# A fused kernel on 8 cores: statistics of the first norm taken from rows, the split of wo moved off GpSimd, squares of the second norm summed on PE

**Profiler page.** One profiled execution on the slowest core, in us unless ns is written; L12 is line 12 of the kernel. 1 busy time (PEld: TensorE's weight loads), 2 busy tenths in 40 slices (PEclk: granted clock), 3 DMA queues, 4 the chain that ended last, 5 costly groups with the idle time before them and its releaser, 6 DMA issues.

```text
span 245.8 us, 5478 instructions; the slowest of 8 cores (242.2 to 245.8 us)
## 1 busy us (share of the span) xinstructions
PE 187.7 (76%) x2310; PEld 137.5 (56%) x2310; DVE 179.5 (73%) x302; ACT 114.3 (47%) x149; POOL 93.5 (38%) x99
## 2 busy tenths in 40 slices
PE   0097686496545089999999889677997997897894
PEld 0031664256423057777788744333677977875794
DVE  3869999949869999533165796983358678887974
ACT  2258966367933691111110678539729630341500
POOL 0478497053230003774340699172136202210100
PEclk9999589559965569999999999997999999999999
DMA  6979940000000000694993000008930000000022
GB/s 115 284 209 304 293 150 3 0 3 4 5 0 0 0 3 0 165 265 95 244 237 84 3 2 1 3 2 288 312 120 3 0 3 0 4 27 0 29 84 80
DMA packets 13374, 21.04 MB, mean 86 GB/s; under 512 B 3595, under 2 KB 12430, under 8 KB 12558
## 3 DMA queue, kind: packets, MB, share of 16 engines
q1 hardware_dynamic: 13350, 20.70, 30.3%
HBM read 16.88 MB, written 1.31 MB: 74 GB/s over the span
## 4 chain that ended last, share of the span: by engine, by line
PE 39%; DVE 29%; ACT 10%; issue 10%; POOL 5%; DMA 5%; SPq 1%; DVEq 0%; POOLq 0%; ACTq 0%
PE psum L540 4%; PE psum L541 4%; PE psum L542 4%; DMA qs<-rt 4%; ACT rawkv L995 3%; DVE prod L1378 3%; POOL raw L1160 2%; PE psum L784 2%; PE psum L783 2%; PE psum L728 2%; PE psum L730 2%; PE psum L729 2%; DVE lw L1274 2%; PE psum L429 2%; PE psum L447 2%
## 5 line engine op out<-in xcount | busy, mean ns | idle before, releaser
L540 PE MATMUL psum<-x,wqk 128*128 128x320 f16 x80 | 24.6, 308 | 7.5 <-DVE x L1410 7.5
L541 PE MATMUL psum<-x,wqk 128*128 128x320 f16 x80 | 24.6, 308 | 0.0
L542 PE MATMUL psum<-x,wqk 128*128 128x320 f16 x80 | 24.6, 308 | 0.0
L728 PE MATMUL psum<-x,wo 128*128 128x160 f16 x104 | 21.8, 233 | 1.5 <-DVE h L1593 1.5
L730 PE MATMUL psum<-x,wo 128*128 128x160 f16 x104 | 21.8, 233 | 0.0
L729 PE MATMUL psum<-x,wo 128*128 128x160 f16 x104 | 21.8, 233 | 0.0
L1150 POOL TENSOR_TENSOR att<-prod 128x320 f32<-128x320 f32 x5 | 8.4, 1679 | 31.5 <-DVE prod L1437 31.5
L783 PE MATMUL psum<-x,wqk 128*128 128x160 f16 x128 | 18.4, 233 | 0.0
L784 PE MATMUL psum<-x,wqk 128*128 128x160 f16 x128 | 18.4, 233 | 0.0
L973 ACT ACTIVATE rt<-att 128x640 f16<-128x640 f32 x5 | 3.7, 737 | 31.2 <-POOL att L1151 26.8
L1130 POOL TENSOR_TENSOR wo<-lw,wo 128x1024 f32<-128x1024 f32 x5 | 12.9, 2586 | 13.6 <-ACT lw L871 13.6
(11 more groups left out here) (267 smaller groups left out, 608.1 us busy)
## 6 DMA issues: line engine op xcount, KB each, us to landing
raw<-in_wq SPq DMA_DIRECT2D x1, 4096.0 KB, 18.5
raw<-in_wo SPq DMA_DIRECT2D x4, 1024.0 KB, 8.3
raw<-in_wf SPq DMA_DIRECT2D x1, 4096.0 KB, 16.0
qs<-rt SPq DMA_DIRECT2D x24, 80.0 KB, 4.7
out<-h SPq DMA_DIRECT2D x8, 160.0 KB, 1.9
rawkv<-in_wk SPq DMA_DIRECT2D x1, 1024.0 KB, 10.3
rawkv<-in_wv SPq DMA_DIRECT2D x1, 1024.0 KB, 12.9
grid<-in_grid SPq DMA_DIRECT2D x1, 840.0 KB
```

The source lines that it names most:

```text
L540: mm(out, w_hi(k), x[:, 0, k, :], start=(k == 0), stop=False)
L541: mm(out, w_hi(k), x[:, 1, k, :], start=False, stop=False)
L542: last = mm(out, w_lo(k), x[:, 0, k, :], start=False, stop=(k == KB - 1))
L728: mm(ps[:, 0:TB], wo[:, 0, k, c], x[:, 0, k, :], start=(k == 0), stop=False)
```

**Old kernel.**

| | before |
|---|---|
| median of 3 runs | 246.27 us (246.14 to 247.72) |
| the profiled execution's own time | 247.8 us |
| its span on the slowest core | 245.8 us (all cores 242.2 to 245.8) |
| PE busy | 187.7 us, 76% |
| VectorE (DVE) busy | 179.5 us, 73% |
| ScalarE (ACT) busy | 114.3 us, 47% |
| GpSimd (POOL) busy | 93.5 us, 38% |
| chain that ended last | PE 39%, DVE 29%, ACT 10%, issue 10%, POOL 5%, DMA 5% |

**Task.**

```python
def layernorm(h): return (h - mean(h)) / sqrt(var(h) + 1e-5)         # over 1024 channels
# tok: the kernel of a diagonal state space model, 128 heads x 64 modes, 1024 steps
dtA = A * exp(log_dt)[:, None]
V = exp(dtA[:, :, None] * arange(1024))
tok = 2 * einsum('chn,hnl->chl', Cc, V).real                         # (16, 128, 1024)
h = concatenate([tok, txt], axis=1)                                  # (16, 160, 1024)
# attn: 32 query heads, 8 key heads of width 32, rotary embedding, causal
x = layernorm(h)
xq, xk, xv = rope(x @ Wq), rope(x @ Wk), x @ Wv
h = h + softmax(causal(xq @ xk.T / sqrt(32))) @ xv @ Wo
# ffn: one bit weights, scales by 8 experts
x = layernorm(h)
routing = softmax(x @ gate_w.T)
h = h + (x * (routing @ in_scale)) @ sign(weight).T * (routing @ out_scale) + bias
```

**Patch.** The norm of the tokens is taken from the rows before they are turned. VectorE makes the mean and the sums of squared deviations of each row by `bn_stats`; PE averages them over the 32 rows of a token with the matrix `row_avg`; the rows are centred and scaled in place, turned a second time into banks of their own (`turned_pair`), and split from there (`high_x`, `low_x`). All 128 tokens go through this as one group of 32 columns by 128 partitions. The texts get their own norm, with sums and products on GpSimd between the amplitudes of the token kernels. h itself is still turned and copied for the residual. The first product (`qk_product(4)`) waits for all of the split, for the texts and for the low part of wk, and takes its low weights last. In the split of wo the scaling and the four subtractions of GpSimd go to ScalarE (its scale operand) and VectorE, which now makes eight low parts, some after the fourth group's normalisation; wf is loaded in four parts behind them. The squares of the experts' scales are summed from a table spread over 128 partitions. In the second norm the squares go to PE as they are, eight products with `avg`, in place of VectorE's reduction and two products. The gate's weights are padded to 32 columns, and its products go to four strips of 32 rows, folded by the product that turns the logits. The diff, cut to its core:

```diff
-            sp.wait_ge(lo_o, 4)
-            sp.wait_ge(lo_pool, 4)
-            sp.dma_start(raw[:, :, :], D["wf"]).then_inc(ld_f, 16)
+            for k in range(0, KB, 2):
+                sp.wait_ge(lo_o, k + 2)
+                sp.dma_start(raw[:, k:k + 2, :], D["wf"][:, k:k + 2, :]).then_inc(ld_f, 16)
...
                 sp.dma_start(experts[r:r + EXPERTS], D["we"]).then_inc(ld_e, 16)
+            sp.wait_ge(normed, 6)
+            sp.dma_start(wg[:, :, :], D["wg"]).then_inc(ld_g, 16)
...
+            def turned_rows(out, rows, semaphore):
+                for n in range(4):
+                    for odd in range(2):
+                        pick = ident[:, :].rearrange("p (h o n) -> p h o n", h=4, o=2)[:, :, odd, :]
+                        last = mm(out[64 * odd:64 * odd + 64, 64 * n:64 * n + 64].rearrange("p (h n) -> p h n", h=4),
+                                  rows[:, 64 * n:64 * n + 64], pick, start=True, stop=True)
+                if semaphore is not None:
+                    last.then_inc(semaphore, 1)
...
+            def turned_pair(u):
+
+                ps, f = bank(f"x{u}")
+                pe.wait_ge(normed_rows, u + 1)
+                for q in range(2):
+                    turned_rows(ps[:, 256 * q:256 * q + 256], rows_normed[:, 2 * u + q, :], f if q else None)
+
+            def variance_of_texts():
+
+                pe.wait_ge(g_ready, GROUPS)
+                pe.wait_ge(text_square_sum, 1)
+                mm(ms[:, 192:256], avg[:, :], text_tree[:, 0, :], start=True, stop=True).then_inc(text_var, 1)
+
+            def means_of_rows():
+
+                pe.wait_ge(ld_r, 16)
+                pe.wait_ge(text_scaled, 1)
+                pe.wait_ge(row_stats, LCHUNKS)
+                for e in range(2):
+                    last = mm(row_first, row_avg[:, :], stats[:, :, :, e, 1], start=(e == 0), stop=(e == 1))
+                last.then_inc(row_means, 1)
+
+            def variances_of_rows():
+
+                pe.wait_ge(row_spread, 1)
+                for e in range(2):
+                    last = mm(row_second, row_avg[:, :], row_dev[:, :, :, e], start=(e == 0), stop=(e == 1))
+                last.then_inc(row_vars, 1)
...
+            pe.wait_ge(diag_ready, 2)
+            pe.wait_ge(text_sum, 1)
+            mm(psum[:, 6, 256:320], avg[:, :], text_tree[:, 0, :], start=True, stop=True)
             total(2, 0, 3, psum[:, 6, :])
+            angles(9)
             turned(0)
-            angles(9)
-            turned(1)
             angles(10)
             kernels(2)
+            kernels(3)
+            turned(1)
             angles(11)
-            kernels(3)
+            kernels(4)
             turned(2)
+            kernels(5)
             turned(3)
-            for q in range(4, LCHUNKS):
-                kernels(q)
-                if 5 <= q < LCHUNKS - 1:
-                    turned(q - 1)
 
...
+            turned(4)
+            variance_of_texts()
+            kernels(6)
+            kernels(7)
+            turned(5)
+            means_of_rows()
+            variances_of_rows()
+            turned(6)
+            turned(7)
+            for u in range(4):
...
+            def variance_half(b, h):
+
+                ps, f = place(f"var{b + 2}")[0:2] if h else bank(f"var{b + 2}")
+                pe.wait_ge(squared, 2 * b + h + 1)
+                for k in range(KB)[HALVES[h]]:
+                    last = mm(ps[:, 0:TB], avg[:, :], xsq2[:, k, :], start=(k == 0), stop=(k == KB - 1))
+                if h:
+                    last.then_inc(f, 1)
...
+                if j == 4:
+                    for u in range(4):
+                        read(pe, f"x{u}")
+                    pe.wait_ge(text_ready, 1)
+                    pe.wait_ge(lo_k, 1)
+                    for a in halves:
+                        ps = bank(f"qk4{'ab'[a]}")[0][:, 0:T]
+                        c = slice(1024 + 128 * a, 1152 + 128 * a)
+                        for k in range(KB):
+                            mm(ps, wqk[:, 0, k, c], x1[:, 0, k, :], start=(k == 0), stop=False)
+                            mm(ps, wqk[:, 0, k, c], x1[:, 1, k, :], start=False, stop=False)
+                    pe.wait_ge(lo_k, 1)
+                    for a in halves:
+                        ps, f = place(f"qk4{'ab'[a]}")[0:2]
+                        c = slice(1024 + 128 * a, 1152 + 128 * a)
+                        for k in range(KB):
+                            last = mm(ps[:, 0:T], wqk[:, 1, k, c], x1[:, 0, k, :], start=False, stop=(k == KB - 1))
+                        last.then_inc(f, 1)
+                    return
...
-                pe.wait_ge((lo_o, lo_pool)[half], 4)
+                pe.wait_ge(lo_o, (4, 8)[half])
...
-                    last = mm(ps[0:EXPERTS, 0:TB], wg[:, k, :], xc[:, k, CB[b]], start=(k == 0), stop=(k == KB - 1))
+                    strip = 32 * (k % 4)
+                    last = mm(ps[strip:strip + 32, 0:TB], wg[:, k, :], xc[:, k, CB[b]], start=(k < 4), stop=(k >= 4))
...
             first_projections(0)
+            pe.wait_ge(diag_ready, 4)
+            pe.wait_ge(sa_free[3], last_scores(3))
+            mm(ms[:, 384 + 4:384 + 6], avg[:, :], sq[:, 4:6], start=True, stop=True).then_inc(tot_full, 1)
             values(5)
             first_projections(1)
...
             projection(1, 0)
             mean(0)
             projection(1, 1)
             gate_half(0, 0)
             gate_half(0, 1)
-            variance(2)
+            variance_half(0, 0)
+            variance_half(0, 1)
             projection(1, 2)
...
             gate_half(1, 0)
             feed_forward(0, 2)
-            variance(3)
+            variance_half(1, 0)
             gate_half(1, 1)
+            variance_half(1, 1)
...
+            def high_x(u):
+
+                ps = full(act, f"x{u}")
+                A(tokens_of(x1[:, 0])[:, :, :, 32 * u:32 * u + 32], ps.rearrange("p (h k c) -> p k c h", k=KB, c=CH), ACT.Copy).then_inc(hi_made, 1)
...
+            act.wait_ge(text_var, 1)
+            roots([(text_root, ms[:, 192:256])], 1)
+            steps_copy(6)
+            steps_copy(7)
+            high_texts()
+            tokens(5)
+            act.wait_ge(row_vars, 1)
+            roots([(row_root, row_second)], 2)
             high_q(0)
...
-
-            def high_x(n):
-                if n == 0:
-
-                    act.wait_ge(square_sum, 4)
-                for h, k in enumerate(HALVES):
-                    act.wait_ge(norm_ready, 2 * n + h + 1)
-                    A(columns(n, x1[:, 0])[:, k], columns(n, xc)[:, k], ACT.Copy).then_inc(hi_made, 1)
...
-            squares(0, [0])
-            tokens(7)
-            squares(0, [1])
-            squares(1)
-            root(0)
-            root(1)
             high_x(0)
             high_x(1)
+            high_x(2)
+            high_x(3)
+            tokens(7)
...
+                act.wait_ge(scale_ready, 2)
+                A(wo[:, 0, k], raw[:, k, :], ACT.Copy, scale=scale[:, 3:4]).then_inc(hi_o, 1)
...
             act.wait_ge(fac_ready, 1)
             probabilities(0)
             probabilities(1)
-            high_o(3)
             inverses(0)
             probabilities(2)
+            high_o(3)
             attention_hi(0)
             inverses(1)
             inverses(2)
+            probabilities(3)
             attention_hi(1)
-            probabilities(3)
             attention_hi(2)
             probabilities(4)
             inverses(3)
             probabilities(5)
+            inverses(4)
             attention_hi(3)
-            inverses(4)
             attention_hi(4)
...
-            act.wait_ge(ld_f, 16)
-            A(wf[:, :, :], raw[:, :, :], ACT.Sign).then_inc(sign_done, 1)
-
             act.wait_ge(scale_ready, 3)
+            act.wait_ge(ld_e, 48)
             act.wait_ge(stacked[3], 96)
             act.wait_ge(stacked[4], 96)
             for a in range(2):
                 A(e16[:, a, :], experts[:, a, :], ACT.Copy, scale=scale[0:96, 4 + a:5 + a]).then_inc(e_hi, 1)
+
+            act.wait_ge(ld_f, 64)
+            A(wf[:, :, :], raw[:, :, :], ACT.Sign).then_inc(sign_done, 1)
...
+            def added_texts(m, ready):
+
+                last = gp.tensor_tensor(text_tree if len(m.shape) == 3 else texts_flat(text_tree), m[:, 0:4], m[:, 4:8], ALU.add)
+                for n in (2, 1):
+                    link(last)
+                    last = gp.tensor_tensor(text_tree[:, 0:n, :], text_tree[:, 0:n, :], text_tree[:, n:2 * n, :], ALU.add)
+                last.then_inc(ready, 1)
+
+            pool.wait_ge(ld_txt, 32)
+            added_texts(texts_of(h2[:, :, :]), text_sum)
             position_amplitudes(4)
             position_amplitudes(5)
+            pool.wait_ge(text_copied, 1)
+            gp.tensor_tensor(texts_flat(text_xc), texts_of(h2[:, :, :]), text_mean_.rearrange("p (b t) -> p b t", b=CH).unsqueeze(1).broadcast_to([P, KB, CH, 32]),
+                             ALU.subtract).then_inc(text_centred, 1)
```

(193 more changed lines are left out.)

200 lines of the change are left out of this document (104 added, 96 removed).

**Predicted.** The prediction saw PE mostly waiting on a serial chain ahead of the first product. It took 6 us there, 3.5 in the attention and 1.5 in the tail off 246.3, giving 235.3; it predicted 235.5 us, range 229 to 242.

**Effect.** Change in run time: -4.6%.

The changed kernel takes 236.23 us in the median, against 246.72 us before in the same series: 10.5 us less. One run of it, at 252.35 us, had four cores at a lower granted clock; the ratio, 0.9535 with a 95% interval of 0.947 to 0.96, is that of the means without it (235.34 and 246.82 us), 11.5 us. The profiled execution spans 227.2 to 234.4 us over the cores, before 242.2 to 245.8.

What follows compares the result with a forecast made beforehand.

Steps and rivals of the forecast that it cites:

- a chain of 15 us: Between last kernel matmul and first product: remaining serial work estimated at 15 us instead of 21.0, a gain of 6.
- the second turning: Ahead of the first product: four normalised pairs turned on PE at about 1.15 us each, 4.6 in all.
- The statistics with their roots: Ahead of the first product: last statistics, two averages, root and Newton step, some fifteen small operations, about 7 us.
- the wo split without GpSimd and the new order: In the attention: lifts the third high part's 1.98 us wait and the fourth group's 2.04 us wait; 3.5 us gained.
- the squares that PE sums in VectorE's place: In the tail: VectorE's 2.46 us reduction goes, PE averages eight blocks, about 2.2 us; 1.5 us gained over both batches.
- the overlap: In the tail: half of PE's about 2.2 us of averaging was to overlap with the squares.
- 2.35 us of its chain: Ahead of the first product: the low part of wk, now inside the hold, counted as 2.35 us.
- The way to a slower time: Text work and eight splits delay kernels and normalisations, hold keeps 21 us, tail costs PE 1.6 more per batch: about 250 us.

**Why the prediction was right in its sum, and where its terms were off.**

**The main cause is the earlier first product.** With the norm taken from rows, the wo split and the sums of squares left as before, the kernel took 238.41 us against 247.02: 8.6 us, where the whole change gained 10.5 by the medians and 11.5 by the means. The first rotation came 7.3 us earlier in the median of the cores, and everything behind it kept the distance, since PE works without a gap through the products of keys and queries (36.00 of 36 us busy from 84 to 120 us); the other 1.4 us came behind the first residual.

The prediction had 6 us from this stage, all of it from a chain of 15 us, in place of 21, between the last kernel matmul and the first product. That chain was too short: it takes 17.0 us in the median of the cores, so the wait gave 4.0 us and not 6. The mis-sized term is the second turning, that of the normalised rows on PE, counted as 4.6 us at 1.15 a pair; on the slowest core, where the chain is 17.1 us, it took 6.13, at a granted clock of 0.61 between 72 and 76 us. The statistics with their roots were counted as 7 and took 7.1. What made up for it stood in no term: the token kernels ended 3.5 us earlier, at 61.7 us in the median where it was 65.2 (3.0 us earlier with the norm on rows alone). That the stage reached the 6 us, and passed them, is luck. Why the kernels end earlier was not tried by itself; in the timeline ScalarE's high part of wk, 2.0 us that stood between their copies, now lies at 46.15 us.

**The attention: right.** The prediction had 3.5 us for the wo split without GpSimd and the new order. This part alone, in the kernel before, gained 3.65 us (243.75 against 247.4); undone in the changed kernel, it cost 2.4 us (238.64 against 236.23). The first probabilities start 6.9 us after the scale of wo where they started 8.4 after it, and the fourth group's 23.2 after it, not 29.4. The move off GpSimd, the order and the loads of wf were not tried apart. A Newton step of VectorE's normalisation, 0.69 us by itself, had taken 1.41 beside GpSimd's subtraction for wo, and takes 0.69 now. In the kernel before (core 4):

```profile
160.48 4.22 POOL L1164 TENSOR_TENSOR wo<-raw,wo 128x1024 f16<-128x1024 f32 x2
163.84 1.41 DVE L1476 SCALAR_TENSOR_TENSOR att<-att 128x512 f32<-128x512 f32 x1
```

The Trainium skill has this in "SBUF — State Buffer", section "SBUF: two separate sides": VectorE and GpSimd share one pair of ports as an exclusive lock. The rows agree: 1.41 against 0.69.

**The tail: the sum fits, the reason does not.** The prediction gave 1.5 us to the squares that PE sums in VectorE's place. Put back, the reduction left the time where it was: 234.86 us against 236.23, with overlapping intervals, and 238.41 against 238.64 without the attention part. The step that failed is the overlap: half of PE's products were to run beside the squares. In the second batch they start only when the squares are done, 0.1 us behind them on the slowest core, with products of the gate between their halves, and from the end of the squares to the logarithm it is 3.15 us in the median of the cores, where it was 2.9; in the first batch it is 2.3 where it was 2.7. The two batches together win 0.1 us. In all, sixteen f32 products (two records each) take PE 5.1 us where four took 2.1. The stretch from the first residual to the end did get shorter in the medians, from 57.5 to 56.7 us, and to 56.1 with the reduction and the attention part put back, so there something else gains: the gate's products in strips take 1.7 us, not 4.8, and VectorE's squares of the experts' scales, 4.8 us on 8 partitions before, left the stretch. With the reduction alone put back it is 57.7 us, so the table does not settle what each part is worth, and none was tried by itself.

**The wait for wk is more than a cost.** The first product waits until VectorE has made the low part of wk, and the prediction took that for 2.35 us of its chain and no more. Without this wait the kernel took 246.6 us, as long as before the change. The product then starts at 77.4 us on core 0 (74.8 to 77.7 over the cores) at a granted clock of 1.00 (2.4 GHz), and between 80 and 82 us the clock of four cores falls to 0.81, where it stays to the end; their spans are 242.7 to 244.8 us, and those of the other four 225.6 to 230.5. With the wait PE rests 3.9 us ahead of the product, not 1.7; seven of eight cores then run at or near the lower level from 80 to 83 us (0.50 to 0.61, 0.50 being 1.2 GHz), some after about a microsecond at 1.00, and all eight have 1.00 from 90 to 120 us. A rest of 1.7 to 2.0 us behind the product, in place of the longer one ahead of it, came after the fall, and all eight cores stayed near 0.82 in the profiled execution: 248.55 us. So the gain of the change hangs on a pause that looks like waste. All 14 runs without the pause had fallen cores; of the 17 runs with it (the changed kernel, and the three with only its other parts put back) one had, that of 252.35 us. Why a rest in this place keeps the clock, the runs don't show: four cores without it kept 1.00 all the same, one core with it ran the product at 1.00 from its start and kept that too, and no other length of the rest was tried.

The Trainium skill, "TensorE: Matmul & The Clock Gate", Part 1, names a third state of 13/16, 1.95 GHz, that a peak-current limit sets for a whole die. 13/16 is 0.81, as the rows have it; that it takes the whole die does not agree with these runs, where cores 0, 1, 4 and 5 fell and their neighbours on the same dies did not.

The way to a slower time that the prediction feared, late text work on GpSimd and late normalisations on VectorE, did not come about: the text work on GpSimd ended ahead of its need (64.20 us plus 1.15), and VectorE's eight splits did push back one normalisation (its inverse was there at 164.85 us, it began at 167.61), but the stretch still got shorter.

**What to carry to other kernels.**

A norm can be taken on the layout that the product before it leaves behind, with small statistics, when the turned layout makes the same work a chain of full passes; count the extra turning at the clock that PE has after a wait. Summing on PE what VectorE reduces paid nothing here, 2.3 and 3.15 us behind the squares against 2.7 and 2.9, so compare the two durations, and see where the products find PE free, first. On eight cores, look at the granted clock of every core before calling a wait ahead of dense products waste: here the time without it was 246.6 us, and the whole gain was gone.

**What was not expected of the hardware.**

- A rest of 3.9 or of 1.7 us ahead of one product went with the clock of the remaining 160 us, in the profiled executions: 0.97 to 1.00 from 90 to 180 us with the longer one, 0.81 on four cores with the shorter, 0.82 on all eight with the shorter and a second rest behind the product.
- Cores fell in pairs: 0 and 1, 2 and 3, 4 and 5, 6 and 7, one to four pairs in each of the 14 runs with the early start, never one core of a pair alone. In the profiled run without the wait it was one pair of each die (0, 1, 4, 5), and the ten times of this kernel lie within 0.6%, since one pair is enough to make the slowest core.
- The cores of the changed kernel lie 7.2 us apart, where they lay 3.6 us apart before. 4.1 us of this are there at the first rotation: 84.35 us on core 4, which ran the first product at 1.00, 88.41 on core 3. On core 3, the slowest, and on core 5 the eight products of the last output took longer than on the others: from the first scaled input of the second batch to the end it was 15.5 us, against 13.8, in a stretch where the page's clock row shows a 7.
- VectorE's two splits of wo took 2.5 us in the unhurried stretch and 3.38 us beside two GpSimd operations (164.31 us).
